# Seven token tiles turned by transposing DMA instead of by TensorE, their scores taken two tiles later

**Profiler page.** The page is one execution under the profiler, slowest core; times in us unless marked ns, Lnnn a source line. Parts: engine busy times, 40 slices in busy tenths (PEclk is TensorE's granted clock), DMA queues, the critical chain, the costliest instruction groups (busy, mean ns, idle before and its releaser), DMA issues.

```text
span 1005.9 us, 13702 instructions
## 1 busy us (share of the span) xinstructions
PE 940.0 (93%) x5123; PEld 423.6 (42%) x5123; DVE 665.1 (66%) x1052; ACT 344.7 (34%) x430; POOL 55.4 (6%) x158
## 2 busy tenths in 40 slices
PE   0658999989999999999999999999999999999998
PEld 0214555544555544333333333334444444444443
DVE  5786778787666536468886546647577576674733
ACT  2874354584455422323332223333112131121200
POOL 0021111220101010000000000000000000000000
PEclk9979999999999999999999999999999999999999
DMA  8985888845566656666676575434436435455332
GB/s 231 411 337 171 308 316 294 313 147 190 188 209 224 226 187 212 177 202 183 207 216 185 181 248 168 129 141 132 168 110 204 162 110 167 133 182 175 97 99 79
DMA packets 67833, 196.58 MB, mean 195 GB/s; under 512 B 7712, under 2 KB 8992, under 8 KB 63392
## 3 DMA queue, kind: packets, MB, share of 16 engines
q1 hardware_dynamic: 67776, 195.81, 59.0%
HBM read 136.99 MB, written 58.79 MB: 195 GB/s over the span
## 4 chain that ended last, share of the span: by engine, by line
PE 75%; DVE 9%; DMA 8%; issue 3%; ACT 3%; SPq 1%; POOL 1%; DVEq 0%; ACTq 0%; POOLq 0%
PE ps L1156 57%; PE ps L988 9%; PE ps L1127 5%; DMA r_ctx<-in_ctx 4%; DVE r_mid L1212 2%; DVE r_big L1202 2%; ACT r_big L815 2%; DVE r_mid L1224 1%; DMA x2T_spill<-r_mid 1%; PE ps L972 1%; DVE stats L1215 1%; DMA r_x<-in_x 1%; DMA r_x<-in_L_ffn_codebooks 1%; DMA x_spill<-r_mid 1%; DMA r_ctx<-x2T_spill 1%
## 5 line engine op out<-in xcount | busy, mean ns | idle before, releaser
L988 PE MATMUL ps<-r_big,r_q1T 128*128 128x512 f16 x1024 | 237.6, 385 | 7.7 <-ACT r_big L815 7.3
L1156 PE MATMUL ps<-r_big,r_ctx 128*128 128x512 f16 x768 | 179.5, 380 | 0.9 <-DVE r_x L1468 0.9
L988 PEld LDWEIGHTS ps<-r_big,r_q1T 128*128 128x128 f16 x1024 | 98.5, 99 | 121.7 <-ACT r_big L815 11.2
L1156 PEld LDWEIGHTS ps<-r_big,r_ctx 128*128 128x128 f16 x768 | 68.7, 98 | 105.4 <-issue 31.7
L1156 PE MATMUL ps<-r_big,r_x 128*128 128x512 f16 x480 | 104.9, 379 | 0.8 <-issue 0.8
L1156 PE MATMUL ps<-r_big 128*128 128x512 f16 x480 | 104.9, 379 | 0.0
L1420 DVE TENSOR_TENSOR r_big<-ps,r_big 128x512 f16<-128x512 f32 x72 | 49.8, 692 | 75.1 <-ACT r_big L920 74.6
L1156 PE MATMUL ps<-w,r_ctx 128*128 128x512 f16 x384 | 87.0, 379 | 0.9 <-DMA r_ctx<-x2T_spill 0.9
L920 ACT ACTIVATE r_big<-ps 128x512 f16<-128x512 f32 x72 | 43.0, 597 | 126.5 <-PE ps L1127 126.4
L913 ACT ACTIVATE r_q1T<-ps 128x512 f32<-128x512 f32 x32 | 18.9, 592 | 169.7 <-PE ps L1156 169.7
L1156 PEld LDWEIGHTS ps<-r_big,r_x 128*128 128x128 f16 x480 | 46.9, 98 | 57.6 <-ACT ps L896 1.3
(11 more groups left out here) (158 smaller groups left out, 1095.9 us busy)
## 6 DMA issues: line engine op xcount, KB each, us to landing
r_ctx<-in_ctx SPq DMA_DIRECT2D x24, 1024.0 KB, 8.9
r_ctx<-x2T_spill SPq DMA_DIRECT2D x48, 512.0 KB, 4.3
r_x<-in_x SPq DMA_DIRECT2D x32, 512.0 KB, 4.4
x_spill<-r_mid SPq DMA_DIRECT2D x32, 512.0 KB, 5.1
x2T_spill<-r_mid SPq DMA_DIRECT2D x16, 1024.0 KB, 5.6
r_ctx<-x_spill SPq DMA_DIRECT2D x48, 256.0 KB, 3.9
out<-r_ctx SPq DMA_DIRECT2D x48, 256.0 KB, 3.6
r_mid<-codes_u SPq DMA_DIRECT2D x34, 256.0 KB, 4.7
```

The costliest lines, as they stand in the source:

```text
L988: return pe.matmul(ps[:, n, :], lhs[:, k, :, e], q2[:, k, e, n * NB:(n + 1) * NB], start=(k == 0 and e == 0), stop=(k == KP - 1 and e == 1))
L1156: mm = pe.matmul(ps[:, bank(n), :], x[k][:, v, :], w[:, k, u, :], start=(name == "P4" and k == 0 and i == 0), stop=(k == 7 and i == 2), sk ...
```

**Timings so far.**

- time, median of 3: 1008.46 us (1008.41 to 1008.68)
- the profiled execution: 1007.67 us, span 1005.9 us
- TensorE matmul (PE) busy: 940.0 us, 93%
- VectorE (DVE) busy: 665.1 us, 66%
- ScalarE (ACT) busy: 344.7 us, 34%
- DMA queue, share of 16 engines: 59.0%
- mean granted TensorE clock: 0.991

**Computes.**

```python
q1 = fake_quant(layernorm(x), s1, z1)          # 8-bit steps
q2 = fake_quant(ctx, s2, z2)                   # ctx: (2, 2048, 2048)
x  = x + q1 @ q2
h  = layernorm(x).reshape(-1, 2048)
dots = layernorm(h @ centroids_w.T) * ln_weight   # 32 classes
m  = softmax(dots) > 0.5
y  = (h @ W.T + bias) * (any(m, token) & any(m, class))
out = x + y                                    # W is put together from codebooks
```

**Change tried.** Tiles 8 to 14 no longer use `turn_x2`. ScalarE casts x2 to its float16 high part in the tokens' own layout, in two halves of 128x1024, VectorE subtracts for the low part, and SyncE issues four transposing DMAs a tile (256 KB each, 1 MB in all) from SBUF to one of two turned buffers. A tile's turned halves are stored by a plain DMA as before, at the end of the following tile. `score` of tile t moves from the end of tile t+1's products to bank 1 of tile t+2's. The two split buffers and one turned buffer lie where the 8-bit codes of q2 lay. Tile 15 is turned by TensorE as before. The loops over tiles 9 to 14 are unrolled.

```diff
+            def turn(t):                                   # SyncE
+                for h in range(2):
+                    sp.wait_ge(lo_ready, t.t * 4 + 2 * h + 2)
+                    if t.t > TB:
+                        sp.wait_ge(xT_stored, 16 * (t.t - 1))
+                        sp.wait_ge(score_done, t.t - 1)
+                    for v in range(2):
+                        sp.dma_start_transpose(turned[t.odd][:, h, v, :, :], split[t.odd][:, v, h * D // 2:(h + 1) * D // 2]).then_inc(xT_turned, 16)
+
+            def split_tile(t, more_x=True):                # SyncE
+                turn(Tile(t.t - 1))
+                for h in range(2):
+                    sp.wait_ge(x1_written, t.t * 4 + (2 * h + 2))
+                    if more_x:
+                        load_x(Tile(t.t + 2), h)
+                    store_x1(t, h)
+                sp.wait_ge(xT_turned, turned_by_dma(t.t))
+                sp.dma_start(xT_half[t.t], turned[1 - t.odd].rearrange("p h v k t -> p (h v k t)")).then_inc(xT_stored, 16)
...
+            def split_hi(t, h):                            # ScalarE
...
+                if t.t >= TB + 2:
+                    act.wait_ge(xT_turned, turned_by_dma(t.t - 1))
+                act.wait_ge(x2_ready, t.t + 1)
+                cols = slice(h * D // 2, (h + 1) * D // 2)
+                nc.scalar.activation(split[t.odd][:, 0, cols], x2[:, cols], ACT.Copy).then_inc(hi_ready, 2)
+
+            def split_tile(t, last=False):                 # ScalarE
+                before = Tile(t.t - 1)
+                if t.t - 2 in SPLIT:
+                    act.wait_ge(lo_ready, 4 * t.t - 4)
+                normalise(before)
+                split_hi(before, 0)
+                split_hi(before, 1)
+                if not last:
+                    quantise(Tile(t.t + 1))
+                    drain_q1T(Tile(t.t + 1))
...
                 pe.wait_ge(lo_ready, t.t * 4 + 4)          # TensorE, score
+                if isinstance(t.t, int) and t.t in SPLIT:
+                    pe.wait_ge(xT_turned, turned_by_dma(t.t + 1))
...
                         if (n, k) == steps[2] and not last:
                             turn_q1(Tile(t.t + 1, 0, 1 - t.odd))
-                        if (n, k) == steps[3]:
+                        if turns and (n, k) == steps[3]:
                             score(before)
+                        if not turns and (n, k) == (1, 3) and t.t - 2 in SPLIT:
+                            score(Tile(t.t - 2))
...
-            tile(Tile(9), steps=LATE)
-            walk(pe, tile, 10, 13)
-            tile(Tile(14))
-            tile(Tile(15), last=True)
+            for t in range(9, 16):
+                tile(Tile(t), last=t == 15, turns=False)
...
+            def split_lo(t, h):                            # VectorE
+                dve.wait_ge(hi_ready, t.t * 4 + (2 * h + 2))
+                cols = slice(h * D // 2, (h + 1) * D // 2)
+                nc.vector.tensor_tensor(split[t.odd][:, 1, cols], x2[:, cols], split[t.odd][:, 0, cols],
+                                        ALU.subtract).then_inc(lo_ready, 2)
+
+            def split_tile(t, last=False):                 # VectorE
+                before = Tile(t.t - 1)
+                if not last:
+                    bn1(Tile(t.t + 1))
+                residual(t, 0)
+                split_lo(before, 0)
+                split_lo(before, 1)
+                residual(t, 1)
+                if t.t - 2 in SPLIT:
+                    keep_score(Tile(t.t - 2))
+                residual(t, 2)
+                residual(t, 3)
...
                 if n == 1:
+                    at[2] = lambda: score(Tile(14))
                     at[15] = lambda: turns(0)
```

More of the change, by code:

```diff
@@ L117, in xattn_ffn @@
         xt = [r_x[:, 0:D], r_x[:, D:2 * D]]
+        turned = [region.rearrange("p (h v k t) -> p h v k t", h=2, v=2, k=KT // 2)
+                  for region in (r_big[:, KP * 2 * N + 4 * D:KP * 2 * N + 6 * D], r_xT)]
         x1 = r_x1[:, :]
@@ L120, in xattn_ffn @@
         xT = r_xT[:, :].rearrange("p (h v k t) -> p h v k t", h=2, v=2, k=KT // 2)
+        split = [r_big[:, KP * 2 * N + h * 2 * D:KP * 2 * N + (h + 1) * 2 * D].rearrange("p (v m) -> p v m", v=2)
+                 for h in range(2)]
         stage = [region.rearrange("p (e n) -> p e n", e=2)
@@ L249, in xattn_ffn @@
         x2_turned = sem("x2_turned")
+        xT_turned = sem("xT_turned")
         hi_ready = sem("hi_ready")
@@ L498, in sums_at, with turned_by_pe, turned_by_dma @@
             return [(p, h, 2)] if i % 2 == 0 else [(p, h, 0), (p, h, 1)]
+        SPLIT = range(TB, T - 1)
+        def turned_by_pe(t):
+            return 4 * (t if t <= TB else TB + t - (T - 1))
+        def turned_by_dma(t):
+            return 64 * (t - TB)
         def walk(engine, tile, first, last):
@@ L581, in _ @@
             tile(Tile(8), at_once=True)
-            walk(sp, lambda t: tile(t), 9, 12)
-            tile(Tile(13))
+            def turn(t):
[15 more added lines that the diff above has]
+                sp.dma_start(xT_half[t.t], turned[1 - t.odd].rearrange("p h v k t -> p (h v k t)")).then_inc(xT_stored, 16)
+            for t in range(9, 14):
+                split_tile(Tile(t))
             def load_operand(n):
@@ L654, in _ @@
                 load_operand(n)
-            tile(Tile(14), more_x=False)
+            split_tile(Tile(14), more_x=False)
             sp.wait_ge(q1_turned, T)
@@ L661, in _ @@
                     load_codes(r)
-            tile(Tile(15), more_x=False)
+            split_tile(Tile(15), more_x=False)
             store_xT(Tile(15), 0)
@@ L799, in drain_hi @@
             def drain_hi(t, g):
-                act.wait_ge(x2_turned, t.t * 4 + (g + 1))
+                act.wait_ge(x2_turned, turned_by_pe(t.t) + (g + 1) if isinstance(t.t, int) else t.t * 4 + (g + 1))
                 if g == 0:
@@ L876, in _ @@
             drain_q1T(Tile(9))
-            walk(act, tile, 9, 14)
-            tile(Tile(15), last=True)
+            def split_hi(t, h):
+                if t.t == TB and h == 0:
+                    act.wait_ge(q2_dve, sum(q2_by_dve(*i) for i in HALVES))
+                if t.t >= TB + 2:
[14 more added lines that the diff above has]
+            for t in range(9, 16):
+                split_tile(Tile(t), last=t == 15)
+            act.wait_ge(lo_ready, 4 * T - 4)
             def set_bank(n):
@@ L979, in score @@
                 pe.wait_ge(lo_ready, t.t * 4 + 4)
+                if isinstance(t.t, int) and t.t in SPLIT:
+                    pe.wait_ge(xT_turned, turned_by_dma(t.t + 1))
+                if isinstance(t.t, int) and t.t > TB:
+                    pe.wait_ge(score_kept, t.t)
+                xT = turned[t.odd] if isinstance(t.t, int) and t.t in SPLIT else turned[1]
                 for k in range(KT):
@@ L992, in _, with tile @@
             LATE = ((2, 3), (3, 2), (3, 5), (4, 0))
-            def tile(t, last=False, steps=USUAL):
+            def tile(t, last=False, steps=USUAL, turns=True):
                 before = Tile(t.t - 1, 0, 1 - t.odd)
@@ L1002, in tile @@
                     for k in range(KP):
-                        if (n, k) == steps[0]:
+                        if turns and (n, k) == steps[0]:
                             turn_x2(before, 0)
                             turn_x2(before, 1)
-                        if (n, k) == steps[1]:
+                        if turns and (n, k) == steps[1]:
                             turn_x2(before, 2)
@@ L1015, in tile @@
                     mm.then_inc(main_done, 1)
-                if steps[3] == (4, 0):
+                if turns and steps[3] == (4, 0):
                     score(before)
@@ L1349, in _ @@
             keep_score(Tile(7))
-            walk(dve, lambda t: tile(t), 9, 14)
-            tile(Tile(15), last=True)
+            def split_lo(t, h):
[15 more added lines that the diff above has]
+                residual(t, 3)
+            for t in range(9, 16):
+                split_tile(Tile(t), last=t == 15)
+            keep_score(Tile(14))
             for g in range(G):
```

**Estimate beforehand.** TensorE was taken to set the pace in tiles 9 to 15: 1008.5 - 14.6 (transposes) + 2.5 (q1 drain stall) + 2 (x and queue) = 998.4 us, range 991 to 1023 us.

**After the run.** New time over old: 1.0047, so close to no change.

The kernel takes 1014.28 us after the change against 1008.68 us before in the same comparison (11 runs each): ratio 1.0047, 95% interval 1.0036 to 1.0059. It became slower by about half a per cent.

What follows compares the result with a forecast made beforehand.

Steps and rivals of the forecast that it cites:

- Transposes off TensorE: Tiles 9 to 15: taking the float32 transposes off TensorE saves 2.1 us a tile, 14.6 us for seven tiles.
- Stall at the drain of q1: Start of six tiles: ScalarE's 1.97 us drain outlasts eight products (1.8 us), stalling about 0.4 us each, 2.5 us.
- Two microseconds for x and the queue: Seven tiles: VectorE's lost slack and later x from 1 MB more on the DMA queue cost 2 us together.
- VectorE's lost slack: VectorE waiting for x: its slack of about 2 us a tile disappears when the tile shortens to some 15 us.
- The way to the other side: Transposes at half rate or less ahead of x's loads: queue needs 19.5 us a tile, about 1027 us; slower's chance 0.32.

**Why the prediction was wrong.**

**The main cause.** The four transposing DMAs of a tile hold SyncE and its queue for 5.4 us, and the loads of x stand behind them in SyncE's order. The next tile's statistics, its low part and so its transposes wait for that x: a round of 17.2 to 18.6 us a tile, against 15.6 us that TensorE needs and 16.8 us that a tile took before. With four plain copies in place of the transposes (2.4 us; the halves then not turned) the kernel took 1002.7 us instead of 1014.3, and tiles 10 to 14 took 78.5 us instead of 88.0. With each copy made twice, to about the transposes' duration, it was back at 1015.2 us, and tiles 10 to 14 took 85.7 us.

**Transposes off TensorE: right, the size a little too big.** I took 2.1 us a tile, 14.6 us for seven tiles. With plain copies a tile took 15.63 us in place of 16.87, 1.24 us less, stall of the next point included; without it about 1.6 us. In the trace before, the first product behind eight float32 transposes starts 0.88 us after their first (256.31 to 257.19), so sixteen take 1.8 us, less than the 2.1 us of their busy time. And one tile gained nothing: tile 9 took 18.6 us with plain copies against 17.6 us before, behind a wait for q1 of 4.4 us.

**Stall at the drain of q1: right.** I expected 0.4 us in six tiles. It is 0.34 us at each tile's start where TensorE was on time (1.7 us in five tiles with plain copies).

**Two microseconds for x and the queue: the step that failed.** I priced the extra 1 MB as room on the queue (5.0 us, 14.5 us needed in a tile of some 15) and took 2 us in all for it and for VectorE's lost slack. The price was near: the transposes took 5.4 us. What I left out is the place. In front of the loads these 5.4 us are not filling of a gap; they lie in a loop that comes round once a tile. In one round of the change's trace: 1.2 us from the low part to the transposes, 5.4 us for them, 1.2 us to the second load (which also waited for VectorE's fourth residual, and so for TensorE), 7.9 us until VectorE takes that half, 2.8 us of statistics and one residual: 18.6 us. Tiles 10 to 14 lost 9.5 us against the run with plain copies, not 2.

**The way to the other side: named, with too high a bar.** I had written that transposes at half the rate of a plain store or less, ahead of the loads of x, would make VectorE and then TensorE wait. That is what happened, without so low a rate: the four transposes took 5.4 us, not 10, with 183 GB/s on the queue where they stood alone (298.5 to 302.5 us). The queue was 86% busy between 250 and 310 us, about 15 us of a tile of 17.5, near the 14.5 us that I had priced, and not full.

**Not foreseen: the clock.** TensorE waited for q1 six times, 12.9 us in all. After the two longest waits, 4.5 and 2.8 us, the granted clock was 0.50 of full speed, from 248 to 251 us and from 320 to 323 us: the lower of TensorE's two levels, 1.2 and 2.4 GHz. After the second of them 20 products took 5.72 us where 0.22 us each would be 4.4. The tiles with these waits have mean clocks of 0.91 and 0.92, and the tile of the 2.8 us wait took 20.25 us instead of 16.9.

**Not foreseen: GpSimd.** Two one-element steps ahead of quantise went from 0.19 to 1.2 and 1.1 us, each time while VectorE took the low part (two inputs from SBUF). The Trainium skill, page "SBUF — State Buffer", section "SBUF: two separate sides", says that a VectorE operation with two SBUF inputs and a GpSimd operation that reads SBUF exclude each other for whole instructions. The trace agrees: each of the two steps ends with one of VectorE's two halves of 1.2 us. It is no main cause: with ScalarE making that bias instead, the kernel took 1016.2 us, and VectorE waited up to 6.1 us for x. Only tile 9 gained, 2.0 us.

**Whether the order alone could be mended.** With both loads before the transposes, tiles 10 to 14 took 82.5 us, and 80.2 us with the score three tiles later and the bias by ScalarE: 7.8 us of the 9.5 us came back with real transposes. But those kernels took 1019.6 and 1012.8 us, since the last two sets of transposes, now issued over 9 to 12 us behind other transfers, came late. In the first kernel TensorE waited 4.9 and 4.0 us for the turned halves of two tiles; in both, a bias load of the second part that stands behind them on SyncE held TensorE, for 2.4 and 8.8 us. The part behind tile 15 took 8 to 9 us longer. Not separated: whether SyncE being held or the 16 engines being busy delays x; the copies made twice take up both. In one round of the change's trace it was in part the queue: the load of the second half of x left 0.03 us after its buffer was free, and VectorE had that half 7.9 us later, against 4.3 us with plain copies.

**What to carry to other kernels.**

Price a new transfer by what stands behind it in the issuing engine's order, and follow the loads behind it round the loop to see whether they return to its own trigger: a transfer that "fits" by its share of the queue can still set the period. When an engine's work is moved to the queue, look also at the first loads of the next stage, since the delay can be pushed there instead of removed. A new wait on TensorE can cost more than its own length, since the granted clock may fall behind it.

**What the runs showed of the hardware.**

- A transposing DMA from SBUF to SBUF: four of 256 KB held SyncE for 5.4 us, 1.3 us each, with 183 GB/s on the queue and its 16 engines 95% busy while they stood alone (298.5 to 302.5 us); four plain copies of the same bytes took 2.4 us. The Trainium skill, page "Advanced Engine Details and Errata", section "X-Bar Transpose (TRN2)", says that transpose DMAs are as fast as regular ones, 350 to 400 GB/s; in this case they were not, and the measurement decides.
- Queued behind 1 MB of loads and stores, the same four took 9.2 us to issue.
